# The end of an experts stage: normalising activations and two first shares move to ScalarE, gathers go ahead of the square roots on GpSimd

### What is the reference?

```python
def _L0_ffn_ref(x, gate_w, gate_b, w1, b1, w2, b2, ws1, bs1, ws2, bs2):
    logits = xf @ gate_w + gate_b
    top_w, top_i = jax.lax.top_k(logits, K)                 # K = 2 of E = 8
    gw = jax.nn.softmax(top_w, axis=-1).astype(xf.dtype)
    combine = (gw[:, :, None] * jax.nn.one_hot(top_i, E, dtype=xf.dtype)).sum(axis=1)
    for e in range(E):
        h = jax.nn.gelu(xf @ w1[e] + b1[e], approximate=False)
        out = out + combine[:, e:e + 1] * (h @ w2[e] + b2[e])
    shared = jax.nn.gelu(xf @ ws1 + bs1, approximate=False) @ ws2 + bs2
    return (out + shared).reshape(orig_shape)
...
x = _layernorm(x + _L0_ffn_ref(x, L0_ffn_gate_w, ...), axis=-1)   # (x - mean) / sqrt(var + 1e-5)
```

### Which lines change?

ScalarE normalises all four chunks, as x * rstd + offset, where VectorE did (x - mean) * rstd. VectorE makes minus the mean beside the variance, and GpSimd multiplies it by the root to get the offset. ScalarE also does the first expert's share of chunks 2 and 3. GpSimd issues all 32 gathers in a row and takes the four roots behind them. VectorE's `combine_second(3)` now stands ahead of `take_down` of the last item.

```diff
         @block.gpsimd
...
             def root(c):
+                part = slice(c * CB, (c + 1) * CB)
                 pool.wait_ge(var_ready, c + 1)
-                pool.tensor_tensor(rstd[:, c * CB:(c + 1) * CB], var[:, c * CB:(c + 1) * CB],
-                                   half[:, c * CB:(c + 1) * CB], ALU.pow).then_inc(rstd_ready, 1)
+                pool.tensor_tensor(rstd[:, part], var[:, part], half[:, part], ALU.pow).then_inc(root_ready, 1)
+                pool.wait_ge(root_ready, c + 1)
+                pool.tensor_tensor(offset[:, part], minus_mean[:, part], rstd[:, part], ALU.mult).then_inc(rstd_ready, 1)
             for c in range(NC):
                 for b in range(c * CB, (c + 1) * CB):
                     for k in range(2):
                         pool.indirect_dma_start(...)
-                if c >= 2:
-                    root(c - 2)
-            root(NC - 2)
-            root(NC - 1)
+            for c in range(NC):
+                root(c)
...
         @block.scalar
...
-            for c in range(NC):
+            def store_turned(c):
                 for k in range(DC):
                     act.wait_ge(xt_done, c * DC + k + 1)
                     nc.scalar.copy(xt[:, k, c * CT:(c + 1) * CT], ps[...]).then_inc(xt_ready, 1)
+            def normalise(c):
+                act.wait_ge(rstd_ready, c + 1)
+                for b in range(c * CB, (c + 1) * CB):
+                    last = nc.scalar.activation(x[:, b, :], x[:, b, :], ACT.Identity, bias=offset[:, b:b + 1],
+                                                scale=rstd[:, b:b + 1])
+                last.then_inc(x_ready, 1)
+            def combine_first(c):
+                act.wait_ge(gathered[c], CB * 2 * 16)
+                for b in range(c * CB, (c + 1) * CB):
+                    last = nc.scalar.activation(x[:, b, :], gather_buffer(0, b), ACT.Copy, scale=rest[:, b:b + 1])
+                last.then_inc(first_ready, 1)
+            normalise(0)
+            combine_first(2)
+            normalise(1)
+            combine_first(3)
+            store_turned(0)
+            normalise(2)
+            store_turned(1)
+            store_turned(2)
+            normalise(3)
+            store_turned(3)
...
         @block.vector
...
             def combine_second(c):
+                if c >= FIRST:
+                    dve.wait_ge(first_ready, c - FIRST + 1)
...
             def statistics(c):
...
+                nc.vector.tensor_scalar_mul(minus_mean[:, c * CB:(c + 1) * CB], mv[:, c * CB:(c + 1) * CB, 0], -1.0)
                 nc.vector.tensor_scalar_add(var[...], mv[...], EPS).then_inc(var_ready, 1)
-            def scale(c):
-                dve.wait_ge(rstd_ready, c + 1)
-                for b in range(c * CB, c * CB + CB):
-                    last = nc.vector.tensor_scalar(x[:, b, :], x[:, b, :], mv[:, b, 0:1], rstd[:, b:b + 1],
-                                                   ALU.subtract, ALU.mult)
-                last.then_inc(x_ready, 1)
...
-            scale(0)
-            combine_first(2)
             combine_second(2)
             add_shared(2)
             statistics(2)
+            combine_second(3)
             take_down(ITEMS - 1)
-            scale(1)
-            combine_first(3)
-            combine_second(3)
             add_shared(3)
             statistics(3)
-            scale(2)
-            scale(3)
```

More of the change, by code:

```diff
@@ L1566, in stage_experts @@
         rstd = s.sb("rstd", [T, B])
+        minus_mean, offset = s.sb("minus_mean", [T, B]), s.sb("offset", [T, B])
         ps = s.banks("ps", 8)
@@ L1585, in stage_experts @@
         gathered = [s.sem(f"gathered{c}") for c in range(NC)]
+        root_ready, first_ready = s.sem("root_ready"), s.sem("first_ready")
         half_ready, norm_chain, var_ready, rstd_ready, x_ready, xt_done, xt_ready = (
@@ L2099, in combine_first @@
                 for b in range(c * CB, (c + 1) * CB):
[L2100 to L2104, removed]
+                    last = nc.vector.scalar_tensor_tensor(out=x[:, b, :], in0=gather_buffer(0, b), scalar=rest[:, b:b + 1],
+                                                          in1=x_acc[:, b, :], op0=ALU.mult, op1=ALU.add)
                 ch.link(last)
             def combine_second(c):
+                if c >= FIRST:
+                    dve.wait_ge(first_ready, c - FIRST + 1)
                 for b in range(c * CB, (c + 1) * CB):
```

### Where does the old version spend its time?

The page is one execution under the profiler, slowest core; times in us unless marked ns, Lnnn a source line. Parts: engine busy times, 40 slices in busy tenths (PEclk is TensorE's granted clock), DMA queues, the critical chain, the costliest instruction groups (busy, mean ns, idle before and its releaser), DMA issues. The chain is left out here.

```text
span 2409.6 us, 48126 instructions
## 1 busy us (share of the span) xinstructions
PE 2189.1 (91%) x15771; PEld 1848.5 (77%) x15771; DVE 1712.7 (71%) x4285; ACT 1281.0 (53%) x2692; POOL 535.5 (22%) x451
## 2 busy tenths in 40 slices
PE   7789999868999977998799999799999999999996
PEld 5578777757999965665678877678888888888885
DVE  2467877775888845666477778677776776877667
ACT  3257666754666634666466767444444444444441
POOL 3200000041111052333100000013333333333333
PEclk9889999988999987999799999899999999999998
DMA  4066666323766521000466665122323323322222
GB/s 117 4 149 136 130 129 131 81 78 102 236 203 211 175 66 35 1 0 0 121 128 143 132 131 136 57 81 77 116 87 100 104 78 110 91 100 88 77 69 84
DMA packets 201755, 246.50 MB, mean 102 GB/s; under 512 B 58481, under 2 KB 176706, under 8 KB 201602
## 3 DMA queue, kind: packets, MB, share of 16 engines
q1 hardware_dynamic: 198050, 235.37, 37.2%
q0 software_dynamic: 3552, 9.18, 1.3%
HBM read 202.95 MB, written 41.55 MB: 101 GB/s over the span
## 5 line engine op out<-in xcount | busy, mean ns | idle before, releaser
L845 ACT ACTIVATE cross_pr<-cross_sc,cross_mn 112x375 f32<-112x375 f32 x512 | 307.5, 607 | 222.4 <-DVE cross_mn L941 221.5
L2431 POOL TENSOR_TENSOR switch_gl<-switch_gb,switch_gh 128x896 fp32r<-128x896 f32 (+1 forms) x128 | 268.6, 2098 | 577.5 <-ACT switch_gh L2613 577.5
L941 DVE CUSTOM_DVE_ANT_0 cross_sc<-cross_ps,cross_masked 112x375 f32<-112x375 f32 x512 | 271.4, 543 | 83.0 <-PE cross_ps L730 80.8
L738 PE MATMUL cross_ps<-all_ident,cross_pr 112*125 112x112 f32 x1536 | 255.7, 275 | 42.8 <-DVE cross_pt L948 41.8
L738 PEld LDWEIGHTS cross_ps<-all_ident,cross_pr 112*125 112x125 f32 x1536 | 232.5, 189 | 68.0 <-DVE cross_pt L948 38.9
L2669 DVE SCALAR_TENSOR_TENSOR switch_vt<-switch_ps,switch_chosen,switch_vt 112x128 f32<-112x128 f32 x512 | 144.0, 344 | 191.0 <-PE switch_ps L106 186.4
L730 PE MATMUL cross_ps<-cross_k,cross_q 96*112 96x376 f32 x512 | 212.7, 416 | 13.2 <-DMA cross_k<-cross_k_dram 11.5
L104 PE MATMUL switch_ps<-switch_vw,switchgates_xh 128*112 128x512 f32 x512 | 209.4, 409 | 4.9 <-ACT switch_vt L2592 4.9
L106 PE MATMUL switch_ps<-switch_vw,switchgates_xl 128*112 128x512 f32 x512 | 202.5, 396 | 0.0
L105 PE MATMUL switch_ps<-switch_vw,switchgates_xh 128*112 128x512 f32 x512 | 202.1, 395 | 0.0
L104 PE MATMUL switch_ps<-switch_gh,switch_ow 128*128 128x448 f32 x512 | 191.3, 374 | 11.6 <-POOL switch_gl L2431 5.5
(11 more groups left out here) (402 smaller groups left out, 5631.1 us busy)
## 6 DMA issues: line engine op xcount, KB each, us to landing
switch_gb<-switch_gt_rows SPq DMA_DIRECT2D x128, 448.0 KB, 3.6
experts_w_raw<-in_L_ffn_w_dram SPq DMA_DIRECT2D x42, 1024.0 KB, 5.5
cross_k<-cross_k_dram SPq DMA_DIRECT2D x96, 375.0 KB, 7.7
cross_k_dram<-cross_ks SPq DMA_DIRECT2D x32, 750.0 KB, 4.5
all_place<-in_ctx_dram SPq DMA_DIRECT2D x32, 375.0 KB
cross_q<-cross_q_dram SPq DMA_DIRECT2D x192, 56.0 KB, 4.3
all_place<-in_L_ffn_v_w_dram SPq DMA_DIRECT2D x16, 512.0 KB, 6.2
all_place<-in_L_ffn_o_w_dram SPq DMA_DIRECT2D x8, 1024.0 KB, 7.4
```

What stands on the lines that cost most here:

```text
L738: last = nc.tensor.transpose(ps[0:KP, TURNED + h % 2, t * T:(t + 1) * T], pr[:, h % NB, t * KP:(t + 1) * KP], ident[0:T, 0:T])
L845: nc.scalar.activation(pr[:, h % NB, :], sc[:, h % NB, :], ACT.Exp, bias=mn[parity][:, h:h + 1], scale=-1.0).then_inc(exped, 1)
L941: nc.vector.tensor_tensor_reduce(out=sc[:, h % NB, :], in0=ps[0:T, SCORES + h % 2, 0:S2], in1=mask_of[:], scale=-0.25, scalar=3e38, op0=AL ...
L2431: pool.tensor_tensor(gl[u % 2][:, experts, :], gb[u % RING][:, experts, :], gh[u % 2][:, experts, :].bitcast(F32), ALU.subtract).then_inc( ...
```

### How fast was the old version?

| | |
|---|---|
| median of three runs | 2395.89 us (2395.76 to 2397.31) |
| span of the profiled execution | 2409.6 us, mean granted TensorE clock 0.960 |
| busy in the span | PE 2189.1 us, DVE 1712.7 us, ACT 1281.0 us, POOL 535.5 us |
| gathers, issued on POOL | 24 from 847.05 us on (the last starts at 877.80), root of chunk 0 at 888.84, the other 8 from 890.08 on (the last starts at 899.00) |
| 868 to 878 us | PE busy 0.49, DVE 0.00, ACT 1.03, POOL 7.56 us |
| 892 to 900 us | PE busy 8.00, DVE 7.86, ACT 0.00, POOL 6.15 us |
| 900 to 905 us | PE busy 4.82, DVE 4.90, ACT 0.00, POOL 1.14 us |
| 905 to 920 us | PE busy 8.00, DVE 11.91, ACT 4.26, POOL 2.25 us |
| first instruction of the next stage on PE | 922.98 us |

### Faster or slower?

Run time stayed within half a per cent, up by 0.28%.

The change made the kernel slower: 2403.68 us, median of nine runs (2400.11 to 2406.21), beside 2397.42 us for the kernel before in the same set of runs. The ratio is 1.0028 with a 95% interval of 1.0018 to 1.0037, which is 6.7 us (0.0028 x 2397.42), between 4 and 9. One run of the kernel before took 4183.59 us; comparisons leave such a disturbed run out.

What follows compares the result with a forecast made beforehand. VectorE was taken to bound the stage's end; 5.1 us removed, about 2.9 us arriving, less a longer ScalarE chain, gave 1.4 us net: 2395.9 - 1.4 = 2394.5 us, range 2389 to 2402.

Steps and rivals of the forecast that it cites:

- The sum: Stage end: normalising and first shares leave VectorE's queue ahead of the last statistics, 5.1 us; net about 1.4 us earlier.
- VectorE's last variance, expected 2.9 us earlier: Last statistics on VectorE: near 911.6 us, as the last chunk's shared part still needs matmuls, their reading and TensorE's turning.
- ScalarE's longer tail: Behind the last statistics: root 1.24 us, offset 0.4, ScalarE's copies and normalisings of 1.6 each replace VectorE's 2.83 us.
- The end of the path: Stage end: ScalarE's queue ends near 915.9 us instead of VectorE's 917.23; turning and copying to xt, 2.4 us, stay.
- The way to a slower kernel that was named: ScalarE's last gelus: gathers in a row lengthen its second stop 5 to 10 us; about 2402 us; slower chance 0.24.
- ScalarE's copy queue alone: ScalarE at the stage end: its queue of copies and normalisings could by itself cost only the gain, about 1.4 us.

### Why was the prediction wrong?

The forecast was 2394.5 us, 1.4 us under the kernel before, in a range of 2389 to 2402 us; measured was 2403.68 us, 6.7 us over the kernel before by the ratio.

**Main cause.** GpSimd takes its instructions in order. With all 32 gathers ahead of the roots, the root of chunk 0 starts 14.6 us after its variance is there (872.38 to 886.93). ScalarE, also in order, stands 14.13 us at the normalising that needs it, and the first share of chunk 2, whose gathers had landed at 878.80, stands behind that. VectorE idles 10.74 us for the share. The kernel before with the new order of gathers alone, ScalarE's work untouched, was slower by 1.0029 [1.0020, 1.0039], as much as the whole change. In the whole change, putting both first shares ahead of the normalising in ScalarE's queue brought it back to 1.0006 [0.9997, 1.0015]. So the late root costs the time, and in the change it reaches VectorE only through ScalarE's order. Either order alone is enough to lose: with the roots put back between the gathers and ScalarE's order kept, the kernel stayed at 1.0024 [1.0015, 1.0033]; VectorE's wait had moved to chunk 3 (6.24 us), and the next stage's first matmuls ran slower.

**The step that failed.** The sum took 5.1 us out of VectorE's queue and let VectorE run on; it held no term for when the root of chunk 0 would come, nor for what ScalarE's queue held behind it. What stood there was a wait of 10.74 us. Nor had it a term for the gathers: even with both first shares ahead in ScalarE's queue, VectorE waited 4.18 us for the share of chunk 3, whose gathers came last. Why the root's term was missed shows in the trace that the sum was read from. There ScalarE had stood still for 11.57 and 4.57 us among its last gelus, so that the variance of chunk 0 came at 888.75, just when 32 gathers in a row would have ended (about 888.6). By these times the new order would have cost next to nothing in that execution; that is an estimate. In a second trace of the same kernel, without stops, the variance is there at 874.48 and the root runs at 878.21; there eight more gathers, 10 us, would come in full between the two. The span of 2409.6 us beside a median of 2395.89 us was the warning: 13.7 us more, although a span of the later traces lies 1.7 us under the time of its own run. The two stops, 16.1 us together, lie just ahead of the rows that were read.

**VectorE's last variance, expected 2.9 us earlier,** came later. From the end of the last gelu to it there are 22.83 us before (876.30 to 899.13, the trace without stops) and 30.98 us after (874.18 to 905.16): 8.15 us more. The work removed is there, 5.12 us in that trace (1.38 + 1.24 + 1.37 + 1.13); the wait of 10.74 us outweighs it. Another 2.05 us go to the wait for TensorE's turning, since the last item's results are now read behind the second share of chunk 3 (898.67); for this the forecast had left about enough, 2.2 us (5.1 - 2.9).

**ScalarE's longer tail** had the expected length: 6.7 us were forecast from the last variance to the last copy (911.6 to 918.3), measured were 6.70 (905.16 to 911.86), beside 5.15 before (899.13 to 904.28). In part that is luck, as its terms were off both ways: the normalising was put at 1.6 us and takes 2.07, the root at 1.24 us and takes 1.01, the offset at 0.4 us with its semaphore, of which the instruction takes 0.20. By the Trainium skill, page "ScalarE: Activation LUTs", section "What ACT_TABLE_LOAD costs", an activation with immediate scale and bias takes 186 ns + 0.833 ns an element, each per-partition pointer adds about 93 ns, and neighbours overlap by about 93 ns. Worked out from the page, as an estimate, four of 256 elements with two pointers take 585 + 3 x 492 ns = 2.06 us, and with one pointer 492 + 3 x 399 ns = 1.69 us. The trace agrees: 2.07 and 1.69 us.

**The end of the path was wrong too.** The sum ended at the last copy to xt, but that copy does not release the next stage. A drain closes the stage on each engine (L46), the next stage starts behind the last drain, and in all six traces that is GpSimd's. The view of L46 for GpSimd and ScalarE (count, duration in ns as least, median and most, start of the first and the last in us), before (the trace without stops) and after:

```profile
L46 POOLq DRAIN  x1: 7407/7407/7407, 899.2 to 899.2; - x1
L46 ACTq DRAIN  x1: 561/561/561, 903.8 to 903.8; - x1
```

```profile
L46 POOLq DRAIN  x1: 6365/6365/6365, 906.3 to 906.3; - x1
L46 ACTq DRAIN  x1: 561/561/561, 911.3 to 911.3; - x1
```

GpSimd's drain ends at 906.57 before and at 912.66 after, each time 6.13 us behind GpSimd's last root or offset; ScalarE's ends 2.26 and 0.76 us ahead of it. The next stage's first matmul follows GpSimd's drain by 1.04 to 1.07 us in all six traces, and the last copy by anything from 1.19 to 3.33 us. From the last variance to the next stage's first matmul there are 8.48 us before (899.13 to 907.61) and 8.56 us after (905.16 to 913.72). So the longer tail cost 0.08 us, where the forecast set 1.5 us against its gain (2.9 - 1.4); what the stage lost, it lost ahead of the last variance.

**The way to a slower kernel that was named,** instruction supply held up by the gathers, gave 2402 us, near the measured time, but it is not what happened. None of the five later traces shows a stop among the gelus, and the one with 32 gathers in a row and nothing else changed lost its time in a wait for the root. What stopped ScalarE in the first trace was not tried and stays open. The remark that ScalarE's copy queue alone "could cost only the gain" looked at the end of that queue; its front, a normalising ahead of a first share, cost the gain and 6.7 us more.

**The account.** From the end of the last gelu to the next stage's first activation on ScalarE, in us, in three parts: to VectorE's last variance, on to the next stage's first matmul, and on to that activation.

| | to the last variance | to the first matmul | to the activation | sum | over the kernel before | by the ratio of times |
|---|---|---|---|---|---|---|
| kernel before, trace without stops | 22.83 | 8.48 | 9.69 | 41.00 (876.30 to 917.30) | | |
| the change | 30.98 | 8.56 | 8.14 | 47.68 (874.18 to 921.86) | +6.68 | +6.7 |
| gathers' order alone | 29.64 | 8.49 | 8.13 | 46.26 (875.30 to 921.56) | +5.26 | +6.9 |
| change, roots put back between the gathers | 27.84 | 8.56 | 9.85 | 46.25 (877.30 to 923.55) | +5.25 | +5.7 |
| change, both first shares ahead in ScalarE's queue | 24.54 | 8.56 | 8.13 | 41.23 (877.82 to 919.05) | +0.23 | +1.4 |

Each row is one trace, and each difference lies within the interval of its ratio (4 to 9, 5 to 9, 4 to 8 and -1 to 4 us). The last part goes by TensorE's clock, as the last section shows: in the change it hides 1.55 of the 8.2 us that the stage lost.

### What carries over to other kernels?

Before an instruction is put behind a block of DMA issues, or work is moved to another in-order queue, ask at what time each operand is ready and who stands behind the one that waits: independent work belongs ahead of the instruction that waits longest. Read such times from an execution whose span agrees with the median; a stop in the traced run can hide just the slack that the change uses up. Before pricing a stage's tail, look for what releases the next stage: here it was GpSimd's drain, and 1.5 us more of ScalarE's work cost 0.08 us. An engine's busy time, here 6.9 us less on VectorE, says nothing of the time when the work taken away is replaced by a wait.

### What did the runs show of the hardware?

A gather of 112 rows holds GpSimd for 0.93 us, and the next starts 1.23 us after it (884.76 to 885.99 in the trace after), so eight of them keep a 1 us root waiting for 10 us.

GpSimd's drain at this stage's end ended 6.13 us behind GpSimd's last instruction in all six traces, although the last gather had landed long before (at 888.71 after the change, where the drain starts at 906.29). In that trace, at the end of other stages in which GpSimd had worked, it ended 0.07 to 0.15 us behind. What it waits for was not tried.

A slower stage got back 1.55 us in the next one. The same sixteen matmuls took 3.56 us there before and 2.01 us after. The timelines of PE, of the kernel before (the trace without stops) and after:

```profile
907.61 3.65 PE L1148 MATMUL coupled_ps<-all_ident,all_place 128*128 128x128 f32 x16 [3.90 <-PEq L49]
912.30 3.56 PE L1159 MATMUL coupled_ps<-coupled_xs,coupled_w 128*128 128x112 f32 x16 [1.04 <-ACT coupled_xs L1298]
```

```profile
909.53 1.76 PE L1885 MATMUL experts_ps<-all_ident,all_x 112*128 112x112 f32 x8 [2.69 <-ACT all_x L1973]
...
918.42 2.01 PE L1159 MATMUL coupled_ps<-coupled_xs,coupled_w 128*128 128x112 f32 x16 [1.04 <-ACT coupled_xs L1298]
```

The views by stretches of the two kernels (us, busy time and instructions of PE, PEld, DVE, ACT and POOL, granted clock as a share of full, DMA share, GB/s) give the clock of those matmuls:

```profile
907.60:912.30 4.70, 3.65 (x16) 3.29 (x17) 0.15 (x1) 2.76 (x6) 2.10 (x10) 0.50 0.03 2
912.30:916.50 4.20, 4.20 (x20) 3.94 (x20) 0.49 (x1) 0.14 (x1) 0.00 (x0) 0.61 0.05 6
```

```profile
913.70:918.40 4.70, 3.65 (x16) 3.28 (x17) 0.15 (x1) 2.75 (x6) 2.11 (x10) 0.61 0.04 5
918.40:921.20 2.80, 2.78 (x20) 2.39 (x20) 0.62 (x2) 0.15 (x1) 0.00 (x0) 1.00 0.04 2
```

Before, the clock is at 0.50 (1.2 GHz) and rises inside the second stretch; after, it rises inside the first and stands at 1.00 (2.4 GHz) for all of the second. With the roots put back between the gathers the clock was at 0.50 through both stretches, 913.70 to 922.10, and the sixteen matmuls took 3.73 us. What moved the rise was not tried.
